# Matmuls without a reader where TensorE waits, and the routing of two batches in four pieces

**Trace summary.** One profiled execution on the slowest core, in us unless ns is written; L12 is line 12 of the kernel. 1 busy time (PEld: TensorE's weight loads), 2 busy tenths in 40 slices (PEclk: granted clock), 3 DMA queues, 4 the chain that ended last, 5 costly groups with the idle time before them and its releaser, 6 DMA issues.

```text
span 389.2 us, 6383 instructions
## 1 busy us (share of the span) xinstructions
PE 298.2 (77%) x1884; PEld 166.7 (43%) x1884; DVE 231.1 (59%) x708; ACT 165.8 (43%) x331; POOL 120.0 (31%) x127
## 2 busy tenths in 40 slices
PE   2648669879878896897876878876877999999910
PEld 1312323323434442354332334324656877887700
DVE  3714876886668879678466877640566333343305
ACT  1101104553445465555445544763554444444400
POOL 1543341143012320434000720430226754444420
PEclk9955658988999899699698999696989999999975
DMA  7268057410330313189000340381111322122037
GB/s 226 79 208 227 10 192 231 123 43 1 124 124 16 108 43 123 43 241 304 16 1 1 97 111 0 87 243 35 29 35 50 86 78 57 49 58 67 8 88 235
DMA packets 28644, 37.91 MB, mean 97 GB/s; under 512 B 4742, under 2 KB 25353, under 8 KB 27755
## 3 DMA queue, kind: packets, MB, share of 16 engines
q1 hardware_dynamic: 18860, 24.81, 21.7%
q10 hardware_dynamic: 7480, 8.49, 7.0%
q0 software_dynamic: 2272, 4.22, 3.3%
HBM read 25.75 MB, written 14.72 MB: 104 GB/s over the span
## 4 chain that ended last, share of the span: by engine, by line
PE 52%; DVE 24%; DMA 8%; issue 6%; POOL 5%; ACT 2%; SPq 1%; POOLq 0%; DVEq 0%; ACTq 0%
PE ps_b L1132 11%; DVE negmax L699 9%; PE ps_a L1008 7%; PE ps_b L1031 6%; PE ps_o L1047 6%; PE ps_a L1149 6%; PE ps_m L976 4%; PE ps_a L1143 3%; DMA stack<-k_dram 3%; DMA stack<-y_dram 2%; POOL rows_dram L459 2%; DMA rows_dram<-rows,place 1%; DVE shift L708 1%; PE ps_m L1069 1%; DVE shift_rest L710 1%
## 5 line engine op out<-in xcount | busy, mean ns | idle before, releaser
L699 DVE TENSOR_REDUCE negmax<-ps_a 128x1 f32<-128x512 f32 (+3 forms) x176 | 108.4, 639 | 35.6 <-PE ps_a L1008 34.1
L540 ACT ACTIVATE work<-ps_b 128x1024 f32<-128x1024 f32 (+3 forms) x128 | 83.8, 702 | 79.5 <-PE ps_b L1031 78.9
L1008 PE MATMUL ps_a<-stack 96*128 96x512 bf16 (+3 forms) x256 | 72.3, 342 | 17.4 <-DVE negmax L699 12.8
L1031 PE MATMUL ps_b<-stack 99*128 99x512 bf16 (+3 forms) x256 | 60.9, 326 | 0.8 <-ACT work L540 0.8
L1132 PE MATMUL ps_b<-stack 128*128 x156 | 55.0, 476 | 0.7 <-ACT stack L594 0.7
L459 POOL DMA_INDIRECT rows_dram<-rows,place x32 | 31.2, 976 | 76.7 <-DVE place L812 52.5
L1008 PEld LDWEIGHTS ps_a<-stack 96*128 96x128 bf16 x256 | 22.8, 103 | 72.6 <-DVE negmax L699 52.2
L486 POOL DMA_INDIRECT y_dram<-stack x39 | 38.3, 982 | 49.6 <-DVE stack L893 29.3
L899 DVE TENSOR_TENSOR stack<-ps_b,stack 128x352 f32<-128x352 f32 x39 | 20.4, 523 | 55.3 <-ACT stack L600 55.3
L1047 PE MATMUL ps_o<-work,v_aug 128*32 128x128 f32 (+3 forms) x512 | 51.4, 476 | 0.1
L1149 PE MATMUL ps_a<-stack 128*128 (+1 forms) x234 | 33.0, 278 | 0.0
(11 more groups left out here) (136 smaller groups left out, 312.8 us busy)
## 6 DMA issues: line engine op xcount, KB each, us to landing
k_dram<-parts SPq DMA_DIRECT2D x9, 384.0 KB, 3.1
stack<-q_dram SPq DMA_DIRECT2D x9, 384.0 KB
stack<-k_dram SPq DMA_DIRECT2D x9, 384.0 KB
stack<-L_ffn_w ACTq DMA_DIRECT2D x2, 1408.0 KB, 16.1
rows_dram<-c_pad SPq DMA_DIRECT2D x8, 322.5 KB
stack<-rows_dram SPq DMA_DIRECT2D x39, 64.5 KB, 1.9
q_dram<-parts SPq DMA_DIRECT2D x12, 128.0 KB, 1.8
stack<-c_qrows SPq DMA_DIRECT2D x3, 384.0 KB
```

Source lines behind the costliest of these rows:

```text
L540: nc.scalar.activation(prob[:, v % 2, 2 * j:2 * j + 2, 0:n], ps_b2[:, j, :, 0:n], ACT.Exp, scale=SCALE).then_inc(exp_done, 1)
L699: nc.vector.tensor_reduce(to[:, a:a + nh, qt], ps_a[:, m % 2, 0:nh * P * (qt + 1)].rearrange("p (a k) -> p a k", a=nh), AXX, ALU.max, nega ...
L1008: last = nc.tensor.matmul(ps_a[:, m % 2, a * keys:(a + 1) * keys], qs(b, h, qt * P, P, SHIFT_ROW), ks(b, h, 0, keys, SHIFT_ROW), start=Tru ...
L1031: last = nc.tensor.matmul(ps_b2[:, j, a, 0:T - kt * P], ks(b, h, kt * P, P, ROWS), qs(b, h, kt * P, T - kt * P, ROWS), start=True, stop=True)
```

**Starting point.**

| | before |
|---|---|
| time, median of 3 runs | 394.44 us (391.29 to 394.46) |
| the profiled execution: its time | 391.05 us |
| its span | 389.2 us |
| TensorE busy | 298.2 us (77%) |
| VectorE busy | 231.1 us (59%) |
| ScalarE busy | 165.8 us (43%) |
| GpSimd busy | 120.0 us (31%) |
| granted TensorE clock, mean | 0.876 |
| on the chain that ended last | TensorE 52%, VectorE 24%, DMA 8%, issue 6% |

**Computes.**

```python
x = x + attention(layernorm(x))     # 16 heads of 8; q = x@wq, k and v from a latent of 64, rope on q and k
                                    # token q sees the keys of its own page of 32 tokens and of the pages before
x = x + experts(layernorm(x))
# experts: scores = softmax(x @ gate_w.T); the 2 best of 8 by scores + bias
# tokens sorted by expert, scaled by their score, then
#     h = silu(xe @ w1[e]) * (xe @ w3[e]);  out += h @ w2[e]      (128 -> 352 -> 128)
```

**Patch.**

`keep_going(place, n)` issues n matmuls of 256 columns in float32, from the identity matrix and the rope table, into a bank whose content nobody needs then. Calls stand before the wait for the shift in all 16 units (3 matmuls), before the wait for the choice of experts in batches 2 and 3 (3), before the wait for batch 3's second norm (2), before the wait for the first block (5) and after the first projections (16). Where they use `ps_m`, `take_bank` now comes before them. VectorE's routing step `pick` is cut into `find`, `pick` and `weigh`. With `choose` they are four steps of the list, each in a step of its own for batches 0 and 1, and the rank matmul and all behind it come 3 steps later there. The order within a batch is the same.

```diff
-            def pick(b):
+            def find(b):
                 dve.wait_ge(best_found, b * 2 * QT + QT)
                 for j in range(QT):
                     nc.vector.max_index(R[6][:, j].bitcast(U32), R[5][:, j], R[4][:, j]).then_inc(best_found, 1)
                 dve.wait_ge(best_found, b * 2 * QT + 2 * QT)
                 routed(nc.vector.tensor_copy(route[:, 7], route[:, 6].bitcast(U32)))
+
+            def pick(b):
                 for k in range(2):
                     routed(nc.vector.tensor_tensor(R[8 + k], expert[:, 0:1, :].to_broadcast([P, QT, NE]),
                                                    over(R[7][:, :, k:k + 1]), ALU.is_equal))
                 nc.vector.tensor_tensor(taken[:], route[:, 8], route[:, 9], ALU.add).then_inc(taken_ready, 1)
+
+            def weigh(b):
                 for k in range(2):
                     routed(nc.vector.tensor_tensor(R[10], R[8 + k], R[3], ALU.mult))
                     routed(nc.vector.tensor_reduce(picked[:, 0, k], R[10], AXX, ALU.add))
...
+            def keep_going(place, n):
+                for _ in range(n):
+                    nc.tensor.matmul(place[:, 0:2 * P], eye[:], rope[:, 0, 0:2 * P], start=True, stop=True)
...
             def transpose_shift(u):
                 if u == 0:
                     pe.wait_ge(eye16_loaded, 16)
+                take_bank("shift", u)
+                keep_going(ps_m, 3)
                 pe.wait_ge(shift_step, 4 * u + 4)
-                take_bank("shift", u)
...
             def turn_xn2(b):
+                take_bank("turn", b)
+                if b == NB - 1:
+                    keep_going(ps_m, 2)
                 pe.wait_ge(xn2_ready, QT * (b + 1))
-                take_bank("turn", b)
...
             def ranks(b):
+                take_bank("ranks", b)
+                if b >= NB - 2:
+                    keep_going(ps_m, 3)
                 pe.wait_ge(taken_ready, b + 1)
-                take_bank("ranks", b)
...
             project_v(0)
+            pe.wait_ge(rope_loaded, 16)
+            keep_going(ps_a[:, 0], 16)
 
             def turn_blk(n):
                 if n == 0:
                     pe.wait_ge(heads_copied, NU)
+                    keep_going(ps_o, 5)
...
-    chain = ("attn", "out", "norm2", "turn", "logits", "gate exp", "choose", "pick", "scale", "scale others", "ranks")
-    for b, when in ((0, (27, 29, 31, 33, 35, 36, 37, 37, 38, 38, 39)), (1, (43, 45, 47, 49, 50, 51, 52, 52, 53, 53, 54)),
-                    (2, (59, 60, 61, 62, 63, 63, 64, 64, 65, 65, 65))):
+    chain = ("attn", "out", "norm2", "turn", "logits", "gate exp", "choose", "find", "pick", "weigh", "scale", "scale others", "ranks")
+    for b, when in ((0, (27, 29, 31, 33, 35, 36, 37, 38, 39, 40, 41, 41, 42)), (1, (43, 45, 47, 49, 50, 51, 52, 53, 54, 55, 56, 56, 57)),
+                    (2, (59, 60, 61, 62, 63, 63, 64, 64, 64, 64, 65, 65, 65))):
```

**Outcome.** New time over old: 0.956, so faster.

| | before | after |
|---|---|---|
| time, median | 394.45 us (391.29 to 395.60, 4 runs) | 377.37 us (374.96 to 383.63, 4 runs) |
| the profiled execution: its time and span | 391.05 us, 389.2 us | 375.89 us, 373.0 us |
| TensorE busy | 298.2 us (77%) | 312.4 us (84%) |
| VectorE busy | 231.1 us (59%) | 229.5 us (62%) |
| granted TensorE clock, mean | 0.876 | 0.951 |

The kernel is faster: the ratio of the times is 0.956, with a 95% interval of 0.948 to 0.964. That is 17.3 us of 394.45 us (0.0439 of it), with an interval of 14 to 20 us. The times before are the four that were measured beside the kernel after.

What follows compares the result with a forecast made beforehand. Head, score stage and switch to the expert blocks were taken as bound by a TensorE-VectorE loop over two maximum banks; 3 + 3 - 3 + 5 + 2 + 1 = 11 us off 394.4 us gave 383.5 us, range 376 to 391 us.

Steps and rivals of the forecast that it cites:

- That it is the work of the matmuls, and the clock by it: TensorE's clock falls to half where it waits; matmuls filling waits keep it up, which matters wherever TensorE is in the loop.
- The shifts: Score stage, three matmuls before each of 16 shifts: 3 us lost by delay, against 5 us from clock dips that don't come.
- The routing in pieces: Score stage: cutting VectorE's two long routing bursts into pieces should return 3 us, their clock included.
- The head (the first 60 us): Sixteen matmuls, 6.9 us, fit into the 8.0 us wait for batch 1's rows; could give 6 us, counted as 3 us.
- The first block: At the first expert block 2.1 us of matmuls fit into 3.4 us of waiting; next 8 us at full clock: 2 us.
- The 1 us for batch 3's routing: Batch 3's routing was said to give 1 us.
- two low stretches of the kernel before: Score stage, from 156 and 188 us: clock low after waits for the shifts and VectorE's long routing burst.
- The slower side: Matmuls end before the wait, clock falls anyway, each costs up to 2.6 us before a shift: 399 us; slower, chance 0.07.
- The other half: Batch 1's later routing holds up GpSimd before batch 2's norm; part of the 399 us case.

**Why the forecast was right, and where its terms were wrong.**

The main cause: the matmuls without a reader and the routing in pieces together keep TensorE at its full clock of 2.4 GHz through the score stage, and neither does it alone. From 60 to 240 us the granted clock was 0.92 before, 0.91 with the pieces alone, 0.95 with the matmuls alone and 1.00 with both. With the pieces alone the kernel took 388.78 us (ratio to before 0.981, 95% interval 0.969 to 0.993), with the matmuls alone 390.65 us (0.991, 0.986 to 0.995), with both 377.37 us (0.956, 0.948 to 0.964). The two alone give 1.9% and 0.9%, 11 us together, and both give 17.3 us; given the intervals, that the joint gain is larger than the sum is likely, and not proven by the times. The gain isn't all clock: cutting the routing into pieces also takes away a stall of TensorE, and from the eighth to the eleventh shift, around batch 0's routing, the pieces alone save 3.1 us and both together 2.8 us.

- **That it is the work of the matmuls, and the clock by it**, was forecast, and a direct run bears it out. With every such matmul cut from 256 columns to 8, at the same places, the kernel took 388.94 us and its mean granted clock was 0.875, that of the kernel before (0.876). So 12.5 us of the gain (9 to 16 us by the intervals) hang on their columns, not on moved waits or on instructions in the queue.
  The Trainium skill, TensorE: Matmul & The Clock Gate, "What's actually happening", says that "the default state is throttled, and activity releases the throttle"; in the head the trace agrees, as TensorE fell to 0.50 during the 8.0 us wait and ran there at 1.00 when that wait was filled. The first 4 us of both kernels don't agree: no matmul runs in them, and the granted clock is 1.00.

- **The shifts: mis-sized.** The forecast set 3 us of delay, from three matmuls of 0.43 us against a mean wait of 1.2 us, against 5 us of clock: 2 us of gain. Without the matmuls at the shifts, all else as in the change, the kernel took 384.95 us, 9.2 us more by the ratios (4 to 14 us). The delay that was forecast is there: in nine units TensorE turned the shift later after VectorE had finished it than before, about 4.4 us in all. The step that failed is the 5 us for the clock, which must have returned at least the 9.2 us that are left after the delay. The reason is how long a low clock lasts: without these matmuls it was 0.70, 0.50 and 0.95 in the three stretches of 4 us behind a wait of 1.91 us, and the units from the third to the eighth shift took 64.7 us, where the change took 62.0 us and the kernel before 64.5 us.

- **The routing in pieces: mis-sized.** The forecast counted 3 us for both bursts. With the routing put back in one burst, the matmuls all in place, the kernel took 390.65 us; by the ratios that is 13.6 us over the change (10 to 17 us). The profiles put 8.6 us of it at the two bursts; 2.9 us stand where both kernels are the same, and one expert block stood elsewhere in batch 3's routing in that kernel. At batch 1's burst VectorE routed for 3.6 us without a break, TensorE stood 2.79 us in a wait for the maxima, where no such matmul is placed, and then worked at half clock for some 10 us, so that the two units from the thirteenth to the fifteenth shift took 29.1 us instead of 22.1 us. The step that failed was to price a stall by its own length with a little clock added; the larger price, where it is paid, is what TensorE does behind it at 1.2 GHz. It isn't always paid: at batch 0's burst in the same kernel TensorE waited 2.75 us, the clock stayed at 1.00, and the burst cost 1.6 us. What decides between the two is open.

- **The head (the first 60 us): fits, and its size isn't shown.** 3 us were forecast for the sixteen matmuls in the 8.0 us wait. Without them the kernel took 380.40 us, 5.6 us over the change by the ratios (1 to 10 us) and 3.0 us by the medians. At the third shift its profile is 3.5 us behind that of the change, but only 0.3 and 0.6 us behind two other kernels with the same head as the change. As the forecast feared, the clock falls again: a projection at 33.73 us takes 2.08 us, one at 25.75 us takes 1.14 us.

- **The first block: wrong.** 2 us were forecast from 8 us at full clock. The five matmuls ended at 248.0 us, TensorE waited 2.53 us more for the rows, and the clock was 0.50 from 252 to 256 us all the same. The wait was only filled in part, and the clock fell in what was left of it. Leaving out these, with those at the ranks and at batch 3's norm, still cost 6.8 us (380.78 us; the interval of the difference is about 2 to 11 us); the profiles put 1.8 us of it in the blocks and 1.3 us at the ranks of batch 2, where the wait was 1.87 us instead of 0.29 us. Another 3.1 us stood in that profile before the removed matmuls begin, so they are the spread between executions. The 1 us for batch 3's routing has no run of its own: the wait for its choice of experts went from 2.08 us to 0.78 us, and the clock behind it from 0.64 and 0.93 to 1.00. For the blocks as a whole 3 us were forecast with it, and the profiles show 1.5 us (124.0 against 122.5 us).

- **A wait that the forecast passed over.** It named two low stretches of the kernel before, from 156 and from 188 us, as the work of the routing burst and of waits for shifts. The second stands behind a wait of 3.03 us for the load of batch 2's stack, which the change doesn't fill. In the change this wait was 2.01 us long and the clock held; in the kernel without the head's matmuls (2.33 us) and in that with the routing in one burst (2.45 us) it fell to 0.58 and 0.57 behind it, and the unit took 15.4 and 15.5 us instead of 13.6 us.

- **The slower side** that was named, matmuls that don't hold the clock up and delay what stands behind them, shows in part with the matmuls but without the pieces: the units around batch 1's routing took 29.1 us, against 25.8 us before, while the kernel as a whole was still 0.9% faster. The other half, that the later routing would hold up GpSimd ahead of batch 2's norm, doesn't show: the one wait of TensorE for the rows of a second norm in the change is batch 3's, 0.5 us.

The forecast of 383.5 us was 6.1 us too high, with 11 us of gain where 17.3 us were measured; the way and the mechanism were right, and the measured time lay in the range, 1.4 us from its lower end, because the range was 15 us wide and not because the terms were. They were added one by one, each with the rest as before. The parts share one clock, so a part's worth depends on whether the others have kept it up: each of the four removals cost 5.6 to 13.6 us (the pieces, and the matmuls at the shifts, in the head and at the rest), and their sum, 35 us, is twice the gain.

**What to carry to other kernels.**

Where TensorE's granted clock dips inside a stage that it bounds, list every wait that stands ahead of a dip, on all the engines that feed it, and treat them together. One that is left can bring the half clock back: behind a wait of 2.79 us the two units around it took 7.0 us more, while behind one of 2.75 us in the same kernel the clock held. Short waits are filled with matmuls that have real columns and write to a bank that is free anyway; a filler can make the work behind it late, so its price is read at each place. A burst of small instructions on the engine that empties the banks is cut to pieces between its regular work. Price such parts by removing one at a time from the finished kernel as well as by adding one to the old.

**What the runs showed of the hardware.**

Matmuls of 8 columns didn't hold the clock: with six passes of 0.73 us in place of 1.46 us at a shift, and the other matmuls cut alike, it was 0.875 on average, though the profile counted TensorE busy for 158.0 of the 180 us from 60 to 240 us (161.3 us in the change, at 1.00). The length of one wait doesn't tell whether the clock falls: in the kernel without the matmuls at the shifts a wait of 1.91 us for a shift, at 79.8 us, was followed by a stretch at 0.50, while in the change a wait of 2.01 us for batch 2's stack, at 176.2 us, with filled waits for shifts on both sides, was followed by none, nor was one of 2.75 us for the maxima, at 150.75 us in the kernel with the matmuls alone. The wait for batch 2's stack was followed by 0.58 and 0.57 where it lasted 2.33 and 2.45 us (without the head's matmuls; with the matmuls alone). Executions of one kernel differ in where the dips lie: in the kernel without the matmuls at the ranks, norm and first block the third shift came at 69.9 us, in the change at 66.8 us, with the same instructions up to there. The Trainium skill, TensorE: Matmul & The Clock Gate, "What's actually happening", says that the gate's observation isn't reset when a kernel starts, which could give such a spread; no run here shows that it is the reason.
